# Graph attention with experts on one core: transposing the probabilities by DMA instead of on TensorE

## The chip, the cores and the metric

The kernel runs on one core of one Trainium2 chip. The metric is the device time of one execution in microseconds. The kernel before takes 2109.16 us (median of three runs, 2107.65 to 2109.99).

## What is computed

A block of graph attention with 8 heads over 2048 nodes of 256 features, and behind it a mixture-of-experts layer. All inputs are float32.

```
x  = x + gnn(layernorm(x), adj)          # x: (2048, 256), adj: (2048, 2048), mostly zeros
x  = x + ffn(layernorm(x))

gnn: q, k, v = (x @ Wq), (x @ Wk), (x @ Wv), each reshaped to (8, 2048, 256)
     a   = softmax(where(adj == 0, -1e6, q @ k.T / 16 + 2 * adj))   # per head, 2048 x 2048
     out = where(adj == 0, 0, a) @ v                                # per head, 2048 x 256
     return concat(heads) @ Wout                                    # (2048, 2048) @ (2048, 256)
ffn: two of eight experts are picked by the mean row; each is gelu(x @ w1 + b1) @ w2 + b2
```

The reshape is a plain one, so a head's q, k and v come from 256 rows of x only, and each of those rows gives 8 positions of the head. Precision is kept with float16 pairs: a float32 operand is split in a high float16 part and the remainder, and a product takes three matmuls (high by high, high by low, low by high; `three`, L458 to L464).

## The kernel before, in words

A **head** is the loop body of `head` on every engine; 8 heads follow one another. A head has two parts.

1. **Projections** (`project`). In 8 blocks of 256 positions, TensorE (PE) makes K, Q, V and V times this head's rows of Wout ("vo"). A block is 48 matmuls 256 columns wide. ScalarE (ACT) copies each PSUM bank to the high part (`copy_proj`, L693) and VectorE (DVE) subtracts to make the low part (`split_proj`, L878).
2. **16 row tiles** of 128 rows by 2048 columns, each in 4 groups (one PSUM bank of 512 columns each). For each tile:
   - `scores` (PE): 4 groups of 6 matmuls, 512 columns wide, into banks 0 to 3.
   - `bias_half` (DVE, L889, twice a tile): logits = scores + 2 * bias, with the running row maximum. The 1 MB of bias of a tile comes by DMA from DRAM, where the first head stored it; `negmax` (L895) is the negated maximum.
   - `exp_row` (ACT, L697): the exponential in place over 2048 columns, with the row sum.
   - `transpose_probs` (PE, L519): per group 4 transposes of 128x128 float32 through the identity matrix into bank 4 or 5.
   - `copy_pT` (ACT, L703) and `split_pT` (DVE, L900): high and low float16 parts of the transposed group, read from PSUM.
   - `weigh` (PE, L530 and L532): per group 4 pairs of matmuls against `vo`, 512 and 256 columns wide.
   - `copy_out` (ACT, L708), `row_scale` and `add_rows` (DVE, L905 to L916): the tile's result is divided by the row sum and added to `rows`.

The order is written out by hand. On PE, group g of tile i is followed by the transposes of the group six groups behind it and then by `weigh` of the group eight groups (two tiles) behind it. Each engine works its list in order; semaphores tie the lists together. At a head's end the last two tiles have their transposes and weighed sums without any scores beside them, and the next head's projections come after that.

The DMA queue of SyncE (SP) holds all data transfers. In the first head, DVE makes the mask of a tile (`mask`, L923), GpSimd (POOL) adds adj to it (L399), and SP stores the result in DRAM (L327) and fetches the next adj tile (L328). In the other heads SP only loads the bias of the tile two ahead (L342), as soon as `negmax` of the tile in the same buffer is there.

The experts' layer (from L636 on) comes after the heads and is not changed but for the place of two of its buffers.

## Time and profile before

| | |
|---|---|
| median of 3 runs | 2109.16 us |
| span of the profiled execution, first to last instruction | 2107.3 us |
| PE busy | 2077.0 us, 99% |
| DVE busy | 1195.5 us, 57% |
| ACT busy | 828.0 us, 39% |
| POOL busy | 131.6 us, 6% |
| DMA, mean | 81 GB/s |

The page shows one profiled execution. Its device time is not listed apart from the three runs, so its span of 2107.3 us stands for it, 1.9 us under the median. PE's busy time counts an instruction from its start to a modelled end, and neighbouring matmuls overlap in it; what a matmul costs is read from the distance between the starts of neighbours.

### The profile page before, as it was taken

How to read it: one execution, taken by the hardware profiler on the slowest of the kernel's cores; microseconds unless marked ns; L12 is line 12 of the kernel's file. 1: busy time of each engine (PE TensorE's matmuls, PEld its weight loads, DVE VectorE, ACT ScalarE, POOL GpSimd, SP SyncE). 2: the span in 40 equal slices, each digit the busy share in tenths (PEclk: the TensorE clock that was granted, in tenths of full speed). 3: DMA queues.
4: the chain of work that ended last, by engine and by line, in shares of the span. 5: the costliest groups of instructions: out<-in, count | busy, mean ns of one | idle time of the engine just before them, and what ended most of it. 6: DMA issues, size and time to landing. Idle time of an engine off the chain costs nothing.

```text
span 2107.3 us, 40612 instructions
## 1 busy us (share of the span) xinstructions
PE 2077.0 (99%) x13521; PEld 1363.9 (65%) x13521; DVE 1195.5 (57%) x2358; ACT 828.0 (39%) x1270; POOL 131.6 (6%) x80
## 2 busy tenths in 40 slices
PE   7999999999999999999999999999999999998999
PEld 6566676667666676667666676667666676665666
DVE  7766655555555555555555555555545556666644
ACT  5433444344433444344433343344334343334322
POOL 1444200000000000000000000000000000011200
PEclk9999999999999999999999999999999999999999
DMA  6644202221222202221222202221222102222000
GB/s 209 236 163 171 108 24 100 80 80 45 80 80 80 84 21 100 80 80 45 80 80 81 83 21 98 80 80 45 80 80 89 71 26 94 80 80 81 11 10 21
DMA packets 37278, 170.21 MB, mean 81 GB/s; under 512 B 3444, under 2 KB 15750, under 8 KB 18822
## 3 DMA queue, kind: packets, MB, share of 16 engines
q1 hardware_dynamic: 37254, 169.90, 22.3%
q8 instruction: 14, 0.23, 0.0%
q14 instruction: 10, 0.08, 0.0%
HBM read 151.01 MB, written 18.87 MB: 81 GB/s over the span
## 4 chain that ended last, share of the span: by engine, by line
PE 97%; DVE 2%; issue 1%; ACT 0%; POOL 0%; DVEq 0%; POOLq 0%; ACTq 0%
PE psum L530 21%; PE psum L462 18%; PE psum L464 18%; PE psum L463 18%; PE psum L532 11%; PE psum L519 11%; DVE w_parts L816 0%; DVE pT_lo L1079 0%; PE psum L471 0%; DVE wo_lo L816 0%; DVE pT_hi L1077 0%; DVE w_parts L822 0%; DVE bias L923 0%; DVE vo L878 0%; DVE vT_lo L878 0%
## 5 line engine op out<-in xcount | busy, mean ns | idle before, releaser
L530 PE MATMUL psum<-vo,pT_hi 128*128 128x512 f16 x2048 | 692.9, 379 | 0.2
L703 ACT ACTIVATE pT_hi<-psum 128x512 f16<-128x512 f32 x512 | 301.7, 594 | 784.3 <-PE psum L519 783.9
L532 PE MATMUL psum<-vo,pT_lo 128*128 128x256 f16 x2048 | 558.2, 273 | 0.0
L900 DVE TENSOR_TENSOR pT_lo<-psum,pT_hi 128x512 f16<-128x512 f32 x512 | 352.6, 690 | 356.4 <-ACT pT_hi L703 356.3
L462 PE MATMUL psum<-k_mem,q_mem 128*128 128x512 f16 x1024 | 388.5, 379 | 0.0
L463 PE MATMUL psum<-k_mem,q_mem 128*128 128x512 f16 x1024 | 388.3, 379 | 0.0
L464 PE MATMUL psum<-k_mem,q_mem 128*128 128x512 f16 x1024 | 388.3, 379 | 0.0
L530 PEld LDWEIGHTS psum<-vo,pT_hi 128*128 128x128 f16 x2048 | 200.4, 98 | 183.9 <-DVE pT_lo L900 1.6
L519 PEld LDWEIGHTS psum<-ident,logits 128*128 128x128 f32 x2048 | 253.5, 141 | 93.9 <-DVE pT_lo L900 1.9
L519 PE MATMUL psum<-ident,logits 128*128 128x128 f32 x2048 | 305.9, 273 | 0.0
L697 ACT ACTIVATE logits<-logits,negmax 128x2048 f32<-128x2048 f32 x128 | 255.4, 1995 | 63.5 <-DVE negmax L895 63.5
L889 DVE CUSTOM_DVE_ANT_0 logits<-psum,bias,max_a 128x1024 f32<-128x1024 f32 x128 | 164.2, 1283 | 173.6 <-PE psum L464 173.6
L532 PEld LDWEIGHTS psum<-vo,pT_lo 128*128 128x128 f16 x2048 | 200.4, 98 | 23.0
L462 PE MATMUL psum<-xT_hi,w_parts 128*128 128x256 f16 x768 | 211.3, 275 | 2.0 <-DVE xT_lo L872 2.0
L463 PE MATMUL psum<-xT_lo,w_parts 128*128 128x256 f16 x768 | 211.2, 275 | 0.0
L464 PE MATMUL psum<-xT_hi,w_parts 128*128 128x256 f16 x768 | 211.1, 275 | 0.0
L889 DVE CUSTOM_DVE_ANT_0 logits<-psum,bias 128x1024 f32<-128x1024 f32 x128 | 156.6, 1224 | 81.5 <-PE psum L464 76.0
L464 PEld LDWEIGHTS psum<-k_mem,q_mem 128*128 (+1 forms) x1024 | 100.2, 98 | 121.2 <-issue 0.5
L462 PEld LDWEIGHTS psum<-k_mem,q_mem 128*128 (+1 forms) x1024 | 100.3, 98 | 119.3 <-issue 0.3
L463 PEld LDWEIGHTS psum<-k_mem,q_mem 128*128 (+1 forms) x1024 | 100.3, 98 | 72.4 <-issue 0.3
L392 POOL TENSOR_TENSOR ln_r<-ln_v,minus_half 128x1 f32<-128x1 f32 (+1 forms) x24 | 14.4, 598 | 1635.8 <-DVE ln_v L835 1635.8
L399 POOL TENSOR_TENSOR bias<-bias,adj_raw 128x2048 f32<-128x2048 f32 x16 | 88.6, 5535 | 137.6 <-DVE bias L923 137.6
(116 smaller groups left out, 1940.3 us busy)
## 6 DMA issues: line engine op xcount, KB each, us to landing
bias<-bias_tiles SPq DMA_DIRECT2D x112, 1024.0 KB, 4.8
adj_raw<-in_adj SPq DMA_DIRECT2D x16, 1024.0 KB, 6.8
bias_tiles<-bias SPq DMA_DIRECT2D x16, 1024.0 KB, 4.8
x_raw<-in_x SPq DMA_DIRECT2D x8, 256.0 KB, 2.7
rows<-in_x SPq DMA_DIRECT2D x2, 1024.0 KB, 8.6
logits<-in_L_ffn_w SPq DMA_DIRECT2D x8, 256.0 KB, 3.7
bias<-in_L_ffn_w SPq DMA_DIRECT2D x8, 256.0 KB, 6.5
logits<-in_L_gnn_Wk SPq DMA_DIRECT2D x3, 512.0 KB, 13.4
```

What stands on the lines that cost most here:

```text
L392: nc.gpsimd.tensor_tensor(ln_r[:, cols], ln_v[:, cols], minus_half[:, cols], ALU.pow).then_inc(ln_steps, 1)
L399: nc.gpsimd.tensor_tensor(by_position(bias[:, k]), by_position(bias[:, k]), by_column(adj_raw[:, k]), ALU.add).then_inc(bias_made, 1)
L462: nc.tensor.matmul(o, a_hi, b_hi, start=first, stop=False)
L463: nc.tensor.matmul(o, a_hi, b_lo, start=False, stop=False)
L464: return nc.tensor.matmul(o, a_lo, b_hi, start=False, stop=last)
L519: mm = nc.tensor.transpose(pT_bank(g, last_tile)[:, b * P:(b + 1) * P], logits[:, par, g * BANK + b * P:g * BANK + (b + 1) * P], ident[:])
L530: nc.tensor.matmul(bank(OUT0 + par), pT_hi[:, g, sl], vo[:, t].rearrange("p a d -> p (a d)"), start=(t == 0), stop=False)
L532: mm = nc.tensor.matmul(bank(OUT0 + par)[:, D:2 * D], pT_lo[:, g, sl], vo[:, t, 0], start=False, stop=(t == NT - 1))
L697: nc.scalar.activation(logits[:, par], logits[:, par], ACT.Exp, bias=negmax[:, par:par + 1], scale=1.0, accum_out=rowsum[:, par:par + 1]). ...
L703: nc.scalar.activation(pT_hi[:, g], pT_bank(g, last_tile), ACT.Copy).then_inc(pT_hi_ready, 1)
L889: nc.vector.tensor_tensor_reduce(logits[:, par, cols], psum[:, 2 * half:2 * half + 2].rearrange("p b n -> p (b n)"), bias[:, par, cols], 2 ...
L900: nc.vector.tensor_tensor(pT_lo[:, g], pT_bank(g, last_tile), pT_hi[:, g], ALU.subtract).then_inc(pT_split, 1)
```

## The change

The probabilities are no longer transposed on PE. ACT makes the high part of a half tile in row layout, from the exponentials in SBUF (`copy_p`, 128x1024), DVE subtracts for the low part (`split_p`), and both lie side by side as `p16[:, q]`, 128 partitions by 2048 float16 values. SP then issues one `dma_start_transpose` per half, which writes 16 blocks of 128x128 to `pT`: 8 of high parts, 8 of low parts. Two halves a tile, 256 in all.

- `weigh` of a group stands ten groups behind the scores instead of eight (`LAG = 10`).
- The bias loads go from SP's queue to ACT's.
- `weigh` of the last groups of a head stands between the K and Q blocks of the next head (`project_kq`). V and vo follow after the scores of the next head's first two tiles (`project_v`, `project_o`), with V in three buffers. The first head keeps the old `project`.
- The blocks of the later heads are written out in full; before they were a loop of four turns.
- In the last head the tail of the weighed sum stands between the transposes of the second layernorm's rows (`x2_group`).

```diff
+LAG = 10
+        p16 = sb("p16", [P, 2, 2, HALF], F16)
+        pT = sb("pT", [P, PT_SLOTS, 2 * HALF // P, P], F16)
...
+            def transpose_half(half, par, q):
+                slot = 2 * par + q
+                sp.wait_ge(p_split, half + 1)
+                sp.wait_ge(pT_used, 2 * half + 2)
+                own_wait(sp)
+                sp.dma_start_transpose(pT[:, slot], p16[:, q].rearrange("p a n -> p (a n)")).then_inc(pT_loaded[slot], 16)
...
-            def transpose_probs(g, par, group, last_tile=False):
-                if not last_tile:
-                    pe.wait_ge(pT_split, group + 1)
-                for b in range(4):
-                    mm = nc.tensor.transpose(pT_bank(g, last_tile)[:, b * P:(b + 1) * P],
-                                             logits[:, par, g * BANK + b * P:g * BANK + (b + 1) * P], ident[:])
-                mm.then_inc(pT_ready, 1)
...
+            def head(h, first, last):
...
+                    step_weigh(h - 1, NT - 2, -2)
+                    step_weigh(h - 1, NT - 2, -1)
+                    pe.wait_ge(xT_split, h + 1)
+                    for i in range(KQ):
+                        project_kq(h, i)
+                        if i % 2 == 1 and i < 12:
+                            step_weigh(h - 1, NT - 2, i // 2)
+                    step_weigh(h - 1, NT - 2, 6)
+                    step_weigh(h - 1, NT - 2, 7)
+                    pe.wait_ge(proj_split, base + KQ)
+                for j in range(8):
+                    step_scores(h, 0, j)
+                if not first:
+                    pe.wait_ge(wo_split, NWO)
+                    for kind, c in VO:
+                        if kind == "v":
+                            project_v(h, c)
+                        else:
+                            project_o(h, c)
+                step_scores(h, 0, 8)
+                step_scores(h, 0, 9)
...
+                with pe.Fori(1, NT // 2 - 1) as pair:
+                    for j in range(2, 10):
+                        step_scores(h, 2 * pair, j)
+                        step_weigh(h, 2 * pair, j - LAG)
...
+            def load_bias(t, par, stored=False):
+                if stored:
+                    act.wait_ge(bias_stored[par], 8 * NT)
+                own_wait(act)
+                act.dma_start(bias[:, par], bias_dram[t]).then_inc(bias_loaded[par], 16)
+
+            def copy_p(h, v, par, q):
+                if h is not None:
+                    act.wait_ge(pT_loaded[2 * (1 - par) + q], h * (8 * NT) + 8 * v + 8 * par)
+                nc.scalar.activation(p16[:, q, 0], logits[:, par, q * HALF:(q + 1) * HALF], ACT.Copy).then_inc(p_hi_ready, 1)
...
+            def slot(h, v, par, loads, stored=False):
+                exp_row(1 - par, h * NT + v - 1)
+                if loads is not None:
+                    load_bias(loads, 1 - par, stored)
+                for q in range(2):
+                    probs(h, v - 1, 1 - par, q)
+                copy_out(1 - par, h * NT + v - 3)
...
+            def split_p(h, v, par, q):
+                dve.wait_ge(p_hi_ready, h * (2 * NT) + 2 * v + q + 1)
+                nc.vector.tensor_tensor(p16[:, q, 1], logits[:, par, q * HALF:(q + 1) * HALF], p16[:, q, 0],
+                                        ALU.subtract).then_inc(p_split, 1)
...
+            def slot(h, v, par, first, last, masked):
+                if masked:
+                    mask(v + 1, 1 - par, True)
+                split_p(h, v - 1, 1 - par, 0)
+                if last and not (isinstance(v, int) and v == 3):
+                    second_norm(v - 4, par)
+                add_bias(h, v, par, 0, first)
+                split_p(h, v - 1, 1 - par, 1)
+                finish(h, v - 3, 1 - par, last)
+                row_scale(1 - par, h * NT + v - 1)
+                add_bias(h, v, par, 1, first)
```

**PE, the loop over pairs of tiles.** A step is the scores of a group (`psum<-k_mem,q_mem`) and the weighed sum of an older group. Before:

```order
L464 MATMUL psum<-k_mem,q_mem 128x512
L517 REGISTER_ALU
L519 MATMUL psum<-ident,logits 128x128 [waits pT_split]
L519 MATMUL psum<-ident,logits 128x128 x3
L530 MATMUL psum<-vo,pT_hi 128x512 [waits pT_split]
L532 MATMUL psum<-vo,pT_lo 128x256
```

Now, at the same place:

```order
L499 MATMUL psum<-k_mem,q_mem 128x512
L560 MATMUL psum<-vo,pT 128x512 [waits pT_loaded1]
L562 MATMUL psum<-vo,pT 128x256
L560 MATMUL psum<-vo,pT 128x512
L562 MATMUL psum<-vo,pT 128x256
```

The four transposes of a step are gone, and the first matmul of a half now waits for the half's DMA (`pT_loaded`) where it waited for DVE (`pT_split`).

**SP, the loop over the heads after the first.** Before, one bias load for each tile:

```order
L342 ISA [waits negmax_ready]
L342 DMA bias<-bias_tiles 128x2048
L340 REGISTER_ALU
L342 ISA [waits negmax_ready]
L342 DMA bias<-bias_tiles 128x2048
```

Now, two transposes for each tile (a tile is shown):

```order
L325 ISA [waits p_split]
L327 DMA_TRANSPOSE pT<-p 128x16x128 [waits pT_used]
L324 REGISTER_ALU
L325 ISA [waits p_split]
L327 DMA_TRANSPOSE pT<-p 128x16x128 [waits pT_used]
```

**ACT, the slot of one tile in the same loop.** `p<-logits` is `copy_p`. Now:

```order
L764 ACTIVATE logits,rowsum<-logits,negmax 128x2048 [waits negmax_ready]
L772 ISA
L772 DMA bias<-bias_tiles 128x2048
L810 REGISTER_ALU
L777 ISA [waits probs_ready]
L778 ACTIVATE p<-logits 128x1024 [waits pT_loaded2]
L778 ACTIVATE p<-logits 128x1024 [waits pT_loaded3]
L786 ISA
L787 REGISTER_ALU [waits pT_used]
L788 ACTIVATE out_lo<-psum 128x256 [waits rows_added]
```

The bias load stands behind the exponential, four copies from PSUM of 128x512 have become two from SBUF of 128x1024, and a copy waits until the same half of the tile before it has been transposed.

## Rows read from the trace of the kernel before

**Rows 1.** The page: busy time, slices, and the chain that ended last by line.

```profile
PE 2077.0 (99%) x13521; PEld 1363.9 (65%) x13521; DVE 1195.5 (57%) x2358; ACT 828.0 (39%) x1270; POOL 131.6 (6%) x80
PEclk9999999999999999999999999999999999999999
...
PE psum L530 21%; PE psum L462 18%; PE psum L464 18%; PE psum L463 18%; PE psum L532 11%; PE psum L519 11%; DVE w_parts L816 0%; DVE pT_lo L1079 0%; PE psum L471 0%; DVE wo_lo L816 0%; DVE pT_hi L1077 0%; DVE w_parts L822 0%; DVE bias L923 0%; DVE vo L878 0%; DVE vT_lo L878 0%
```

**Rows 2.** Windows: window, length, busy times; PEclk, DMA share, GB/s close each row.

```profile
76.00:125.00 49.00, 49.00 (x294) 29.90 (x293) 33.58 (x58) 18.69 (x28) 27.11 (x5) 1.00 0.50 178
350.00:399.00 49.00, 49.00 (x293) 29.70 (x291) 25.82 (x56) 18.57 (x28) 0.00 (x0) 1.00 0.23 86
313.23:549.83 236.60, 236.56 (x1543) 155.36 (x1541) 126.60 (x252) 94.01 (x145) 0.69 (x1) 1.00 0.20 72
```

**Rows 3.** The chain in time, second and third head: start, us, what.

```profile
345.72 0.44 PE psum L519 x4
348.75 0.44 PE psum L519 x4
...
549.83 0.87 PE psum L519 x8
...
786.41 0.87 PE psum L519 x8
```

**Rows 4.** Timeline of PE in the third head: start, us, line, operation, tiles.

```profile
551.83 0.60 PE L519 MATMUL psum<-ident,logits 128*128 128x128 f32 x4
552.27 0.38 PE L530 MATMUL psum<-vo,pT_hi 128*128 128x512 f16 x1
552.48 0.27 PE L532 MATMUL psum<-vo,pT_lo 128*128 128x256 f16 x1
552.59 0.38 PE L530 MATMUL psum<-vo,pT_hi 128*128 128x512 f16 x1
...
553.57 0.38 PE L462 MATMUL psum<-k_mem,q_mem 128*128 128x512 f16 x1
```

**Rows 5.** Groups by form: ACT and DVE work per tile, block and half.

```profile
L703 ACT ACTIVATE pT_hi<-psum 128x512 f16<-128x512 f32 x512 | 301.7, 594 | 784.3 <-PE psum L519 783.9
L697 ACT ACTIVATE logits<-logits,negmax 128x2048 f32<-128x2048 f32 x128 | 255.4, 1995 | 63.5 <-DVE negmax L895 63.5
L708 ACT ACTIVATE out_lo<-psum 128x256 f32<-128x256 f32 x128 | 49.2, 384 | 99.5 <-PE psum L532 99.5
L713 ACT ACTIVATE w_parts<-logits 128x1024 f16<-128x1024 f32 x8 | 8.4, 1049 | 3.4 <-DMA logits<-in_L_gnn_Wv 3.4
...
L900 DVE TENSOR_TENSOR pT_lo<-psum,pT_hi 128x512 f16<-128x512 f32 x512 | 352.6, 690 | 356.4 <-ACT pT_hi L703 356.3
L889 DVE CUSTOM_DVE_ANT_0 logits<-psum,bias,max_a 128x1024 f32<-128x1024 f32 x128 | 164.2, 1283 | 173.6 <-PE psum L464 173.6
L878 DVE SCALAR_TENSOR_TENSOR vT_lo<-psum,vT_hi 128x512 f16<-128x512 f32 x64 | 44.2, 691 | 20.1 <-ACT vT_hi L693 20.1
L816 DVE SCALAR_TENSOR_TENSOR w_parts<-logits,w_parts 128x1024 f16<-128x1024 f32 x8 | 14.1, 1764 | 0.6 <-ACT w_parts L713 0.6
L816 DVE SCALAR_TENSOR_TENSOR w_parts<-bias,w_parts 128x1024 f16<-128x1024 f32 x4 | 4.9, 1226 | 0.9 <-ACT w_parts L713 0.9
```

**Rows 6.** DMA issues: destination, source, queue, count, KB each, median us to landing.

```profile
bias<-bias_tiles SPq DMA_DIRECT2D x112, 1024.0 KB, 4.8
...
logits<-in_L_gnn_Wout SPq DMA_DIRECT2D x3, 512.0 KB, 3.7
out_rows<-rows SPq DMA_DIRECT2D x6, 256.0 KB, 2.8
...
out_rows<-rows SPq DMA_DIRECT2D x4, 128.0 KB, 2.1
```

**Rows 7.** Timeline of SP's queue in the first head.

```profile
81.20 0.35 SPq L327 DMA_DIRECT2D bias_tiles<-bias  x1
```

**Rows 8.** Waits of PE: engine, line, waited for, us in total, times, longest.

```profile
PE psum L462 <- DVE vT_lo L878: 5.9, 3, 3.5
PE psum L462 <- issue: 3.6, 1, 3.6
```

More of the change, by code:

```diff
@@ L749, in head @@
[L749 to L760 removed]
+                    copy_xT(XT0, xT_hi[:], h + 1)
@@ new lines, in head @@
+                if not first:
+                    load_bias(2, 0)
+                for q in range(2):
+                    probs(h, 0, 0, q)
+                if not first:
+                    copy_block(h, vo_block("v", 0))
+                exp_row(1, h * NT + 1)
+                if not first:
+                    load_bias(3, 1)
+                    copy_block(h, vo_block("v", 1))
+                    copy_block(h, vo_block("v", 2))
+                probs(h, 1, 1, 0)
+                if not first:
+                    copy_block(h, vo_block("o", 0))
@@ new lines, in head @@
+                probs(h, 1, 1, 1)
+                if not first:
+                    for i in range(vo_block("o", 0) + 1, PROJ):
+                        copy_block(h, i)
+                slot(h, 3, 1, None if first else 4)
+                with act.Fori(2, NT // 2 - 1) as pair:
+                    for k2 in range(2):
+                        slot(h, 2 * pair + k2, k2, None if first else 2 * pair + k2 + 1)
+                slot(h, NT - 2, 0, None if first else NT - 1)
+                slot(h, NT - 1, 1, None if last else 0, first)
@@ L774, in _ @@
             head(H - 1, False, True)
-            for g in range(4, 8):
-                copy_x2T(g)
+            last_outputs()
+            copy_x2T(7)
             act.wait_ge(gate_steps, 4)
@@ new lines, in add_bias @@
+            def add_bias(h, v, par, half, first):
+                u2 = h * (2 * NT) + 2 * v
+                if first:
+                    there = bias_made, v + 1
+                else:
+                    there = bias_loaded[par], h * (8 * NT) + 8 * v + (16 - 8 * par - 8 * NT)
+                bias_half(half, par, u2, there)
+            def slot(h, v, par, first, last, masked):
[9 more added lines that the diff above has]
+                add_bias(h, v, par, 1, first)
@@ L978, in head @@
                 else:
[L979 to L983 removed]
+                    split_xT(XT0, xT_hi[:], xT_lo[:], h + 1)
+                    split_p(h - 1, NT - 1, 1, 0)
+                    split_p(h - 1, NT - 1, 1, 1)
+                    finish(h - 1, NT - 3, 1, False)
@@ L984, in head @@
+                    row_scale(1, h * NT - 1)
+                    for i in range(8):
+                        split_block(h, i)
+                    finish(h - 1, NT - 2, 0, False)
+                    for i in range(8, KQ):
+                        split_block(h, i)
+                    finish(h - 1, NT - 1, 1, False)
+                add_bias(h, 0, 0, 0, first)
+                add_bias(h, 0, 0, 1, first)
                 if first:
                     mask(2, 0, True)
-                bias_half(0, 1, u2 + 2, bias_there(1, 1))
@@ L1003, in head @@
+                slot(h, 3, 1, first, last, first)
+                with dve.Fori(2, NT // 2 - 1) as pair:
+                    for k2 in range(2):
+                        slot(h, 2 * pair + k2, k2, first, last, first)
                 if not last:
                     head_stats(h + 1)
-                split_pT(2, at + 2)
-                row_scale(0, u3 + 3 * (NT - 2))
-                split_pT(3, at + 3)
-                split_pT(0, at + 4, True)
-                if last:
-                    second_norm(NT - 3, 1)
@@ L1011, in head @@
-                split_pT(1, at + 5, True)
+                slot(h, NT - 2, 0, first, last, first)
                 if not last:
                     head_rows(h + 1)
-                finish(NT - 2, 0)
-                split_pT(2, at + 6, True)
-                row_scale(1, u3 + 3 * (NT - 1))
-                split_pT(3, at + 7, True)
-                if last:
-                    second_norm(NT - 2, 0)
-                    for g in range(4):
-                        split_x2T(g)
-                else:
-                    split_xT(PT0, xT_hi[:], xT_lo[:], h + 2)
```

453 lines of the change are left out of this document (253 added, 200 removed).

## The prediction

> **What bounds the kernel now.** I read the page first. PE is busy 99% of the span at full granted clock, no other engine is above 57%, and the chain that ended last lies on PE's matmul lines almost throughout: 21% on the wide weighed sum, 18% on each of the three product lines, 11% on the narrow weighed sum, 11% on the transposes L519 [rows 1]. A window of 49 us in the tile loop has PE busy for all 49, and so has a whole head of 236.6 us but for 0.04 [rows 2]. So in the tile loop nothing is waited for; time leaves the kernel only with PE's work, and whatever stalls PE is added in full.
>
> Durations of PE are misleading (a transpose shows 273 ns), so I take distances. A step recurs every 3.03 us, its four transposes are 0.44 us of the chain [rows 3], and the timeline agrees: they start at 551.83 and the next matmul at 552.27 [rows 4]. A 512-column matmul is 0.21 us and a 256-column one 0.11 us (552.27, 552.48, 552.59). A step is 1.29 scores, 0.44 transposes and 1.30 weighed sum, a tile four steps, 12.13 us. Sixteen tiles are 194 us of the head's 236.6 us; 8 blocks of 48 matmuls at 0.11 us are the other 42.
>
> **The change, part by part.**
>
> *Transposes off PE.* 8 heads x 16 tiles x 4 groups are 512 steps, each 0.44 us shorter: -225.3 us. A step becomes 2.59 us, a tile 10.37 us. This holds if everything else of a tile fits in 10.37 us.
>
> *ACT.* A tile costs 18.57 us over 49/12.13 = 4.04 tiles, 4.6 us [rows 2]. Four copies of 0.594 us go, two of 1.05 us (the 128x1024 copy from SBUF) come [rows 5], and a DMA issue of about 0.35 us, as SP's took [rows 7]: 4.7 us. Hidden by PE's 10.37; if it weren't, it would be ACT's exponential that PE waits for.
>
> *DVE.* 25.82/4.04 = 6.4 us a tile. Four splits of 0.690 go (2.8 us), two of 128x1024 from SBUF come. The nearest rows are 1.23 and 1.76 us [rows 5]; with 1.23, the one without the crowd of the start, DVE has 6.1 us, with 1.76 7.1 us. In the first head it has 33.58/4.04 = 8.3 us, up to 9.0 us. Nothing on PE's path in any case.
>
> *The crossbar DMA.* The trace has none, so I bound it. A half is 128 x 4 KB = 0.52 MB, the size of the Wout load, landed in 3.7 us [rows 6]. The engines move 86 GB/s at a share of 0.23 [rows 2], 374 GB/s when all are busy: 1.4 us of engine time a half is the lower end. Rows of 1 KB cost more: from 128 KB to 256 KB landing grows by 0.7 us, which is 8 pieces on each of 16 engines, 88 ns a piece. If the crossbar takes 256-byte pieces at that price each, a half is 128 pieces an engine, 11.2 us: the upper end. I take 2.3 us of engine time, from 3.7 us to landing less the 1.4 us that the small transfers take beside their bytes (2.1 - 0.7), because size and source rows of 4 KB are nearest to that row. Two halves and the bias (0.23 x 12.13 = 2.8 us) are then 7.4 us of the 10.37: hidden. The bias load keeps two tiles of notice on ACT's queue.
>
> For the crossbar alone the Trainium skill has two figures that speak for opposite ends. "DMA: Bandwidth & Descriptors" (Latency and other measured facts) gives 261 GB/s for a strided DMA transpose; by it a half would be an estimated 2.0 us and the sum the same. "VectorE: DVE Perf Modes" (The three transpose paths) gives 1309 ns for one 128x128 by the crossbar and advises TensorE where PSUM will do; if its price held block after block, a half would be an estimated 21 us. That is the third rival below. No row of this case shows either.
>
> *Latency.* From a tile's last scores to the weighed sum of its first group are seven steps, 18.1 us. In them lie the second bias half 1.3 and `negmax` 0.15, the exponential with its row sum 2.2, a copy 1.05, a split 1.23, and some 0.5 for handing over: 6.4 us. So 11.7 us are left for landing of the first half; the second has more, being wanted two steps later. Tighter is the copy of the next tile into the same `p16` half: it comes 10.37 us after this one, 8.0 us after this split is done. Landing of 3.7 us, or 7 us beside a bias load, fits in both. LAG of ten is therefore enough.
>
> *First head.* SP's queue now holds mask stores, adj loads and transposes in one line. A store stands before the transposes of the tile ahead of it, but the mask is made at the start of a slot and the probabilities at its end, so it is not waited for. The engines are the matter: share 0.50 [rows 2] is 6.1 us a tile, with 2 x 2.3 it is 10.7 against 10.37. That costs 0.3 us x 16 = 5 us.
>
> *Head borders.* The weighed sum between K and Q blocks costs the same matmuls in another place: 0. It gives ACT and DVE cover (0.6 and 0.69 us a block against 1.29 on PE) while they finish the last tile. But after the scores of the next head's first two tiles, PE goes to V at once, while ACT has the exponentials and copies of both tiles to do. The third V block waits for the split of the first, which on DVE stands behind both splits of tile 0 and a bias half. Laying out the orders with the durations above, PE is there about 2 us early, and handing over adds some: 2.5 us for each of 7 borders, +18 us. Ends: 0 and 6 us each (all of exponential, two copies and two splits, 6.6 us, uncovered). The gaps of the old first head, 5.9 us for the V split [rows 8], stay.
>
> *Tail.* The last tile's weighed sum stands behind 3 older groups, 4 more and the first transposes of the second norm, about 10 us; its half lands at about 10 us. 0, at worst +3.
>
> *Sum.* 2107.3 - 225.3 + 18 + 5 = 1905.0 us of span; with the 1.9 us between this span and the median of the runs, **1907 us**. The likeliest case's own range, with borders from 0 to 6 us and the first head from 0 to 15, is 1884 to 1942.
>
> **The rivals.**
>
> 1. *The gain is cut: the DMA engines or the borders fill up.* If a half takes 4.0 us of engine time, a tile is 2 x 4.0 + 2.8 = 10.8 us, 0.43 us over PE, 112 tiles +48 and the first head +60: about 2000 us. Or PE fetches instructions at each turn of the now long head body: one "issue" gap of 3.6 us exists, at a change of section [rows 8], 7 to 14 of them are +25 to +50, 1932 to 1957 us. Against the second: a head's turn before cost nothing of 236.6 us [rows 2]. For the first: no row shows the crossbar. Chance 0.17.
> 2. *No net change:* a half at 4.5 us or so eats the whole gain, or the transposes wait so on the bias that both lose. It would give 2100 to 2113 us; a narrow target. Chance 0.01.
> 3. *Slower: the crossbar works piece by piece or block by block.* It decides from a half of (12.13 - 2.8)/2 = 4.7 us on, when a tile of DMA work is longer than a tile of PE work was. At half the upper end, 5.6 us, a tile is 14.0 us: 128 x (14.0 - 12.13) = +239, about 2350 us. At 11.2 us it is 25.2 us, +1673, about 3780 us. For it: 256-byte pieces are smaller than anything in the rows, and 88 ns a piece of 1 KB is a real price. Against it: pieces of 1 KB (88 ns) and the 374 GB/s of 8 KB rows (350 ns a piece an engine) show that a piece costs mostly by its bytes. Chance 0.12.
>
> **How the numbers follow.** The forecast has 0.70, cut gain 0.17, no change 0.01, slower 0.12. 0.2% is 4 us, about what a measurement of this kernel can tell. Faster by more: 0.87; within: 0.01; slower: 0.12. Since the slower case lies far off, the range leaves it out, and so it takes in most of the cut gain: 1884 to 1990 us. Its lower end is a crossbar and borders that cost nothing.
>
> **What would show it.** L519 is gone; the step on PE is 2.59 us and a head about 211 us instead of 236.6. PE stays above 97% busy; waits on `pT` are near nothing; the DMA share in the loop goes from 0.23 to near 0.7. The transposes of a half land in 3 to 7 us. PE's waits at L497 (V blocks, on the splits) sum to some 18 us at seven borders. It is wrong if the weighed sum L560 waits for DMA in every tile (rival 1 or 3), if the head loop shows gaps on "issue" (rival 1), or if a transpose shows much more than 4 us between starts.

## The result, and the profile after

The changed kernel takes **2004.42 us** (median of four runs, 2001.36 to 2007.86), 0.9504 of the time before, with a 95% interval of 0.949 to 0.9518. It is faster by 105 us, where 202 us were forecast; it lies 97 us above the forecast and outside the range. The profiled execution has a span of 1999.2 us, 108.1 us under the 2107.3 of before. So the 225.3 us of transposes left, and 117.2 us came in: that wants explaining.

The page of the changed kernel: busy times, granted clock and DMA share in 40 slices, the chain that ended last, the two halves of the new path, and the transposes. They answer to [rows 1], [rows 5] and [rows 6].

```profile
PE 1883.7 (94%) x11473; PEld 1130.6 (57%) x11473; DVE 1216.1 (61%) x2102; ACT 799.4 (40%) x1014; POOL 133.4 (7%) x80
...
PEclk9899899999999999999999999999999999998999
DMA  6788773788358835884488636883488356663000
...
PE 70%; DVE 12%; issue 10%; ACT 4%; DMA 3%; ACTq 1%; DVEq 0%; POOL 0%; SPq 0%; POOLq 0%
...
L1014 DVE TENSOR_TENSOR p<-logits,p 128x1024 f16<-128x1024 f32 x256 | 373.1, 1460 | 346.4 <-ACT p L778 346.2
...
L778 ACT ACTIVATE p<-logits 128x1024 f16<-128x1024 f32 x256 | 257.7, 1050 | 39.5 <-DMA pT<-p 25.0
...
bias<-bias_tiles ACTq DMA_DIRECT2D x112, 1024.0 KB, 4.8
...
pT<-p SPq DMA_TRANSPOSE x256, 4.4
```

PE was idle for 30.3 us of the span before (2107.3 - 2077.0) and is now for 115.5 (1999.2 - 1883.7). DVE, though busy for only 61%, has 12% of the chain. The mean of a split is 1.46 us, where a quiet one is 1.22: some of the 256 are much longer than the others.

The windows tell where. I take the moment at which PE transposes the next head's normalised rows (`x_norm`), which comes once a head, and the start of the experts' layer. Before, the first head, the six middle ones and the last (the columns are those of [rows 2]):

```profile
11.00:257.75 246.75, 240.79 (x1520) 156.40 (x1521) 177.39 (x281) 104.70 (x158) 89.28 (x17) 0.98 0.47 170
257.75:1677.29 1419.54, 1419.34 (x9242) 932.03 (x9241) 759.54 (x1513) 565.36 (x871) 4.14 (x6) 1.00 0.20 73
1677.29:1930.24 252.95, 244.89 (x1604) 162.15 (x1603) 159.68 (x391) 100.63 (x157) 19.72 (x31) 0.99 0.17 61
```

After, the same three stretches, and 50 us of the tile loop:

```profile
11.00:271.53 260.53, 217.04 (x1186) 121.66 (x1187) 226.28 (x231) 95.81 (x119) 91.07 (x17) 0.91 0.75 217
271.53:1552.91 1281.38, 1260.59 (x7706) 755.73 (x7705) 729.79 (x1326) 545.51 (x681) 4.14 (x6) 0.99 0.65 160
1552.91:1821.97 269.06, 233.44 (x1426) 139.77 (x1425) 161.09 (x372) 100.80 (x131) 19.67 (x31) 0.98 0.54 130
850.00:900.00 50.00, 50.00 (x272) 26.36 (x271) 29.41 (x58) 22.23 (x25) 0.69 (x1) 1.00 0.84 206
```

The marker stands in the changed kernel ahead of 13.0 us of PE work that was before it (nine groups of weighed sum at 1.30 us and one of scores at 1.29 have moved behind it). With that put right, and a saving of 28.2 us a head (16 x 4 x 0.44):

| stretch | expected change | seen | time that came in |
|---|---|---|---|
| first head | -28.2 - 13.0 = -41.2 | +13.8 | **55 us** |
| six middle heads | -169.0 | -138.2 | **31 us**, 5.1 a head |
| last head and tail | -28.2 + 13.0 = -15.2 | +16.1 | **31 us** |

In the loop itself PE is busy for all of 50 us: there the change does what was forecast. The 117 us are in the first head, at the borders and in the last head. PE's waits by cause, which answer to [rows 8]:

```profile
PE psum L497 <- DVE max_a L1003: 44.2, 20, 3.8
PE psum L497 <- DVE vT_lo L1020: 23.3, 13, 2.6
...
PE psum L497 <- DVE max_b L1003: 6.2, 2, 4.0
...
PE psum L560 <- DMA pT<-p: 2.8, 2, 2.0
```

`max_a` is the first bias half of a tile: scores wait for a PSUM bank that DVE has not emptied. Of the 44.2 us, 28.9 are in the first head and 15.3 in the last. The crossbar, on which I put all my doubt, is waited for by PE for 2.8 us in all.

### The profile page after: what moved, and what is told of

Same layout as the page of the kernel before. It is cut to its first block, busy times and chain, and to the rows that moved or that the text cites. A ratio compares the mean times of both kernels' runs of the same rounds, so it can differ in the third digit from the quotient of the medians.

```text
span 1999.2 us, 32712 instructions
## 1 busy us (share of the span) xinstructions
PE 1883.7 (94%) x11473; PEld 1130.6 (57%) x11473; DVE 1216.1 (61%) x2102; ACT 799.4 (40%) x1014; POOL 133.4 (7%) x80
## 4 chain that ended last, share of the span: by engine, by line
PE 70%; DVE 12%; issue 10%; ACT 4%; DMA 3%; ACTq 1%; DVEq 0%; POOL 0%; SPq 0%; POOLq 0%
PE psum L560 17%; PE psum L497 15%; PE psum L499 15%; PE psum L498 15%; PE psum L562 9%; DVE p L1014 3%; DMA pT<-p 3%; DVE logits L1003 3%; ACT p L778 2%; ACT logits L764 1%; DVE rows L1037 1%; DVE out_sum L1033 1%; DVE w_parts L930 0%; DVE stats L940 0%; ACTq L772 0%
## 5 line engine op out<-in xcount | busy, mean ns | idle before, releaser
L560 PE MATMUL psum<-vo,pT 128*128 128x512 f16 x2048 | 698.9, 382 | 2.8 <-DMA pT<-p 2.8
L1014 DVE TENSOR_TENSOR p<-logits,p 128x1024 f16<-128x1024 f32 x256 | 373.1, 1460 | 346.4 <-ACT p L778 346.2
L562 PE MATMUL psum<-vo,pT 128*128 128x256 f16 x2048 | 561.5, 274 | 0.0
L497 PE MATMUL psum<-k_mem,q_mem 128*128 128x512 f16 x1024 | 392.0, 383 | 51.8 <-DVE max_a L1003 44.2
L560 PEld LDWEIGHTS psum<-vo,pT 128*128 128x128 f16 x2048 | 201.7, 98 | 243.3 <-issue 8.3
L778 ACT ACTIVATE p<-logits 128x1024 f16<-128x1024 f32 x256 | 257.7, 1050 | 39.5 <-DMA pT<-p 25.0
L562 PEld LDWEIGHTS psum<-vo,pT 128*128 128x128 f16 x2048 | 201.6, 98 | 71.1 <-issue 1.9
L497 PE MATMUL psum<-xT_hi,w_parts 128*128 128x256 f16 x768 | 212.4, 277 | 25.6 <-DVE vT_lo L1020 23.3
L402 POOL TENSOR_TENSOR ln_r<-ln_v,minus_half 128x1 f32<-128x1 f32 (+1 forms) x24 | 15.3, 639 | 1427.9 <-DVE ln_v L949 1427.9
L497 PEld LDWEIGHTS psum<-xT_hi,w_parts 128*128 128x128 f16 (+1 forms) x768 | 76.1, 99 | 45.6 <-DVE vT_lo L1020 27.3
L903 ACT ACTIVATE adj_raw<-psum,b1T 128x512 f32<-128x512 f32 x64 | 44.0, 687 | 116.2 <-PE psum L499 116.1
```

Of the source, the lines that this page charges most:

```text
L497: nc.tensor.matmul(o, a_hi, b_hi, start=first, stop=False)
L560: nc.tensor.matmul(bank(OUT0 + par), pT[:, slot, at], vo[:, t].rearrange("p a d -> p (a d)"), start=(t == 0), stop=False)
L562: mm = nc.tensor.matmul(bank(OUT0 + par)[:, D:2 * D], pT[:, slot, 8 + at], vo[:, t, 0], start=False, stop=(t == NT - 1))
L778: nc.scalar.activation(p16[:, q, 0], logits[:, par, q * HALF:(q + 1) * HALF], ACT.Copy).then_inc(p_hi_ready, 1)
L903: nc.scalar.activation(hid[:, n % 2], bank(n % 2), ACT.Gelu, bias=b1T[:, n:n + 1], scale=1.0 / W_SCALE).then_inc(gelu_ready, 1)
L1014: nc.vector.tensor_tensor(p16[:, q, 1], logits[:, par, q * HALF:(q + 1) * HALF], p16[:, q, 0], ALU.subtract).then_inc(p_split, 1)
```

## Where the first head's time went

DVE's timeline in the first head, and POOL's beside it:

```profile
168.64 2.05 DVE L1044 TENSOR_SCALAR bias<-adj_raw 128x2048 f32<-128x2048 f32 x1 [0.33 <-issue]
171.65 5.72 DVE L1014 TENSOR_TENSOR p<-logits,p 128x1024 f16<-128x1024 f32 x1 [0.96 <-ACT p L778]
177.30 1.21 DVE L1003 CUSTOM_DVE_ANT_0 logits<-psum,bias 128x1024 f32<-128x1024 f32 x1
...
178.44 1.22 DVE L1014 TENSOR_TENSOR p<-logits,p 128x1024 f16<-128x1024 f32 x1
```

```profile
170.77 5.53 POOL L409 TENSOR_TENSOR bias<-bias,adj_raw 128x2048 f32<-128x2048 f32 x1 [8.78 <-DVE bias L1044]
```

One split takes 5.72 us and the next, of the same form, 1.22. The long one begins 0.9 us after POOL's add of adj has begun (170.77 to 176.30) and ends some 1 us after it: it looks as if DVE got nothing done while POOL's instruction ran, and then did its own 1.2 us. No wait is shown; the instruction just seems long. Before the change the tile loop did not feel it: DVE's splits there read the transposed group from PSUM, and `add_rows`, which reads SBUF twice, fell between the adds (0.48 us in every tile of the first head). But the same thing stood in the trace of before at the start, in DVE's and POOL's timelines:

```profile
39.04 5.58 DVE L816 SCALAR_TENSOR_TENSOR w_parts<-logits,w_parts 128x1024 f16<-128x1024 f32 x1
...
45.75 1.21 DVE L816 SCALAR_TENSOR_TENSOR w_parts<-logits,w_parts 128x1024 f16<-128x1024 f32 x1
```

```profile
38.01 5.54 POOL L399 TENSOR_TENSOR bias<-bias,adj_raw 128x2048 f32<-128x2048 f32 x1 [31.77 <-DVE bias L923]
```

These are of the eight whose mean, 1.76 us, stands in [rows 5].

Theory A: POOL's add holds a DVE instruction that reads two operands from SBUF. Theory B: DVE is short of time, or the DMA engines (share 0.75 here) are. Three runs move the add, and one puts it where none was.

### pool_waits: the add begins after the splits

```diff
+            def add_adj(t, k, splits):
+                pool.wait_ge(mask_made, t + 1)
+                if splits is not None:
+                    pool.wait_ge(p_split, splits)
...
+                    add_adj(2 * c + k, k, 4 * c + 2 * k - 2)
```

> From the fourth tile of the first head on, POOL's add of adj waits until both splits of the tile two before are done; nothing else is changed. Theory: the split p<-logits,p, whose operands all lie in SBUF, stands still while POOL's 5.5 us add runs (5.4 to 5.7 us instead of 1.22), and that is what makes a tile of the first head 14.2 us. Then the splits fall to 1.2 us each, the tile of the first head to about 10.4 us, PE's waits on the bias halves there vanish, and the kernel gains some 13 x 3.8 = 50 us: about 1955 us. Rival: the splits are slow because the DMA engines write SBUF at a share of 0.81 at that time (mask store, adj load, transposes). That traffic per tile stays, so the splits stay at 5 us and the time within 5 us of 2004.

Measured: 2008.97 us (2007.11 to 2011.79), 0.9529 of before [0.9513, 0.9545]: no gain. The trace of DVE says why:

```profile
174.33 1.22 DVE L1021 TENSOR_TENSOR p<-logits,p 128x1024 f16<-128x1024 f32 x1 [0.96 <-ACT p L785]
...
177.75 0.42 DVE L1040 TENSOR_TENSOR out_sum<-psum,out_lo 128x256 f32<-128x256 f32 x1
178.41 5.37 DVE L1044 SCALAR_TENSOR_TENSOR rows<-out_sum,rinv,rows 128x256 f32 x1 [0.23 <-DVE out_sum L1040]
```

```profile
177.98 5.51 POOL L410 TENSOR_TENSOR bias<-bias,adj_raw 128x2048 f32<-128x2048 f32 x1 [9.19 <-DVE p L1021]
```

The splits are 1.22 us, and the hold has gone to the next instruction with two SBUF operands, `add_rows`: 5.37 us in place of 0.48. PE's wait moved with it, to `max_b` (37.9 us). The miss says more than a hit: what is held is a kind of instruction, not the split.

The Trainium skill, "SBUF — State Buffer" (Who interferes with whom), states this: a VectorE instruction with two SBUF inputs and a GpSimd instruction that reads SBUF exclude each other for the whole of the first one, while VectorE with at most one SBUF input, outside the modes that use both of its ports, does not meet it. The rows agree for the first half: 5.72 against 1.22, 5.37 against 0.48.

### pool_window: the add begins where no two-operand instruction follows

POOL waits for `add_rows`, and in the first head DVE's slot does both splits and `finish` first, then both bias halves and the mask.

```diff
-                    pool.wait_ge(mask_made, 2 * c + k + 1)
...
+                    add_adj(2 * c + k, k, (rows_added, 2 * c + (k - 1)))
...
-                add_bias(h, v, par, 0, first)
+                if not first:
+                    add_bias(h, v, par, 0, first)
...
+                if first:
+                    add_bias(h, v, par, 0, first)
```

> In the first head, the three DVE instructions of a slot that read two tensors from SBUF (both splits and the addition to rows) stand together, with the first bias half behind them, and POOL's add of adj waits for them (for the rows of tile t-4). Theory: DVE holds back any instruction with two SBUF operands while a POOL instruction runs, as pool_waits showed for the splits and then for rows<-out_sum,rinv,rows. From the addition to rows to the next split are about 6 us now, more than POOL's 5.53. Then no DVE instruction of the loop is stretched, a tile of the first head is 10.4 us, and the time is 2004 - 13 x 3.8 - some 8 us of clock = about 1947 us. Rival: POOL and DVE hold each other back whatever the operands (the bias halves, with one operand in PSUM and one in SBUF, are stretched as well), or the first head is bound by its DMA traffic (share 0.81): a tile stays above 13 us and the time above 1990 us.

Measured: 1969.40 us (1965.70 to 1973.67), 0.9333 [0.9315, 0.9351]: 35 us less, where 57 were expected, though POOL, DVE and the DMA engines have the same work as before. The marker of the first head came at 236.95 us instead of 271.53. So it was the meeting of the two and not the amount of work. One thing is still held:

```profile
162.13 1.23 DVE L1010 CUSTOM_DVE_ANT_0 logits<-psum,bias 128x1024 f32<-128x1024 f32 x1 [0.20 <-issue]
...
165.08 4.16 DVE L1051 TENSOR_SCALAR bias<-adj_raw 128x2048 f32<-128x2048 f32 x1
169.17 1.21 DVE L1021 TENSOR_TENSOR p<-logits,p 128x1024 f16<-128x1024 f32 x1
```

```profile
161.81 5.54 POOL L410 TENSOR_TENSOR bias<-bias,adj_raw 128x2048 f32<-128x2048 f32 x1 [5.36 <-DVE rows L1044]
```

The bias half, which reads PSUM and one operand of SBUF, runs inside the add and takes 1.23, but the mask, which reads one tensor from SBUF, takes 4.16 us where it takes 2.05 alone: it ends 1.9 us after the add's end, as if it began there. By the rule of the page of the Trainium skill just named, a VectorE instruction with one SBUF input is free unless it runs in a mode that uses both ports. The bias half agrees; the mask agrees only if it is in such a mode, which no run shows.

The cure is not whole. With 41.2 us saved the marker would stand at 257.75 - 41.2 = 216.6 us, and it is 20 us behind that. The held mask lies in every tile there, and the DMA share from 140 to 200 us is 1.06; no run separates these two.

### dve_adds_adj: DVE does the add itself, POOL none

```diff
-                    nc.gpsimd.tensor_tensor(by_position(bias[:, k]), by_position(bias[:, k]),
-                                            by_column(adj_raw[:, k]), ALU.add).then_inc(bias_made, 1)
...
+                nc.vector.tensor_tensor(by_position(bias[:, par]), by_position(bias[:, par]),
+                                        by_column(adj_raw[:, par]), ALU.add).then_inc(bias_made, 1)
```

> In the first head DVE adds adj itself, right behind the mask, and POOL does nothing there. Theory: DVE's closed chain of a slot is 9.7 us with 3.35 us of waiting in it; mask and addition are 2.05 + about 2.3 us, 1.1 us more than the wait, so a tile is about 10.8 us against 14.2: 13 x 3.4 = -44 us and some clock, about 1953 us. Rival: it is DVE's total work in the first head that counts (8.3 us a tile before this, now 10.6), so that the tile comes to 12 us or more and the time stays above 1975 us.

Measured: 1989.74 us, 0.9438 [0.9418, 0.9458]: 15 us less. No split is long now, but the add is dearer than I took it (2.3 us):

```profile
L1042 DVE TENSOR_TENSOR bias<-bias,adj_raw 128x2048 f32<-128x2048 f32 x16 | 62.3, 3891 | 2.4 <-DVE bias L1038 1.7
```

With 3.9 us of it a DVE slot is 12.6 us, over PE's 10.37 and with hardly a gap in it. So both marks of the rival are met (12 us or more, over 1975 us): in this run DVE's own work bounds the first head. In the changed kernel it did not, for there a slot was 14.2 us with less work in it: DVE was given 62 us more to do, and the kernel still became faster once nothing was held.

### pool_noise: the hold made where there was none

POOL adds `adj_raw` to itself in twelve tiles of each of six heads, 72 times. The sum is not used.

```diff
+                with pool.Fori(0, 6) as c:
+                    for k in range(2):
+                        pool.wait_ge(p_split, 2 * (h * NT) + 4 * c + 2 * k + 2)
+                        pool.wait_ge(noise_made, 12 * h + 2 * c + (k - 11))
+                        own_wait(pool)
+                        nc.gpsimd.tensor_tensor(adj_raw[:, 0], adj_raw[:, 1], adj_raw[:, 1], ALU.add).then_inc(noise_made, 1)
```

> The changed kernel, and in heads 2 to 7 POOL adds two resident SBUF tensors of 128x2048 in each of the first 12 tiles, beginning when the tile's second split is done; nobody waits for it and nothing else is changed. Theory: the next DVE instruction with all operands in SBUF, rows<-out_sum,rinv,rows, is held until POOL ends (about 5 us instead of 0.48), the closed chain of 9.7 us becomes 14.3 us, and the kernel loses 72 x 3.9 = 280 us: about 2285 us. Rival: the hold in the first head comes from the first head's own traffic or from both engines touching the bias buffers; POOL's idle add then costs nothing, 2004 us within 10.

Measured: 2133.59 us (one run), 129 us more than without it, and slower than the kernel before the change.

```profile
911.65 3.65 DVE L1046 SCALAR_TENSOR_TENSOR rows<-out_sum,rinv,rows 128x256 f32 x1 [0.22 <-DVE out_sum L1042]
```

```profile
911.42 3.60 POOL L421 TENSOR_TENSOR adj_raw<-adj_raw 128x2048 f32<-128x2048 f32 x1 [9.40 <-DVE p L1023]
```

The sign and the place are as theory A has them, and DVE's and PE's own work is unchanged. The size is less than half of what I expected: an add whose rows lie in one piece takes 3.60 us and not 5.53, so `add_rows` loses 3.2 us (3.65 - 0.48) of which the loop's slack takes 0.7; tiles then follow by 13.0 us, 2.6 over the old pitch. Of a head's twelve adds two fall beside the border and hold no `add_rows` there. Ten held tiles are 26 us; the last three tiles of the head follow by 9.5 to 9.8 us and win some of it back, so heads follow by 236.0 us instead of 213.6, which is 134 us in six.

### Why a hold of 4 us costs 4 us a tile

DVE's slot in the quiet loop of the changed kernel:

```profile
862.34 1.28 DVE L1003 CUSTOM_DVE_ANT_0 logits<-psum,bias,max_a 128x1024 f32<-128x1024 f32 x1 [0.71 <-PE psum L499]
...
863.67 0.15 DVE L1009 TENSOR_SCALAR negmax<-max_b 128x1 f32<-128x1 f32 x1
867.20 1.23 DVE L1014 TENSOR_TENSOR p<-logits,p 128x1024 f16<-128x1024 f32 x1 [3.37 <-ACT p L778]
...
872.72 1.28 DVE L1003 CUSTOM_DVE_ANT_0 logits<-psum,bias,max_a 128x1024 f32<-128x1024 f32 x1 [0.72 <-PE psum L499]
```

A slot is 10.38 us from one start to the next. DVE works for 6.1 of them, as forecast. But the 3.37 us in the middle are no slack: DVE made `negmax`, ACT needs it for the exponential (2.2), then copies (1.05), and only then can DVE split. The closed chain DVE, ACT, DVE is 9.66 us long, and **0.72 us** is all that is left, not the 10.37 - 6.1 = 4.3 that busy time suggests. A hold of 4.5 us in that chain makes a tile 14.2 us, which is what the first head shows.

## The last head: norm_in_wait

Here the changed kernel puts the second layernorm's work of each tile (`second_norm`) between the first split and a bias half, inside the same chain. The slot was 12.33 us, 1.96 over PE's. The rivals were DVE's total work, something in the tail, and the transfers. POOL's small add in the layernorm is none: in the changed kernel's last head no single split is above 1.3 us. The experiment moves the work to the start of the slot, into the 3.4 us in which DVE waits for ACT:

```diff
-                split_p(h, v - 1, 1 - par, 0)
...
+                    tile_stats(h, v - 4, par, True)
                     second_norm(v - 4, par)
+                split_p(h, v - 1, 1 - par, 0)
```

> In the last head, DVE's second layernorm of a tile (statistics and scaling, some 2.7 us) moves from between the bias halves and splits to the start of the slot, where DVE waits 3.35 us for ACT's exponential and copy. Theory: DVE's slot is a closed chain (split, bias half, split, rows, bias half, negmax, exponential, copy) of 9.7 us, and what is put inside it lengthens the tile while what fits in the 3.35 us is free. The last head's tile goes from 12.33 to about 10.4 us and the kernel gains 12 x 1.95 = 23 us: about 1980 us. Rival: the last head's tile is bound by DVE's total work or by something in the tail; then moving work inside the slot changes nothing, 2004 us within 5.

Measured: 1980.72 us (1976.58 to 1984.89), 0.9388 [0.9368, 0.9407]: 23.7 us less. Windows in the last head, of the changed kernel and of this one:

```profile
1657.62:1682.29 24.67, 23.23 (x126) 12.06 (x125) 15.56 (x38) 8.73 (x11) 2.55 (x4) 1.00 0.69 170
```

```profile
1657.00:1707.00 50.00, 50.00 (x271) 26.36 (x270) 37.84 (x92) 22.18 (x25) 7.83 (x10) 1.00 0.84 206
```

PE is busy for all of 50 us, with the same DVE work and with more of it in each microsecond (37.84 in 50 against 15.56 in 24.67), and with a higher DMA share (0.84 against 0.69): shown as a matter of place in the chain, not of amount.

## The borders

At a border PE waits twice, for two different V splits; this is the second of seven:

```profile
538.04 0.28 PE L497 MATMUL psum<-xT_hi,w_parts 128*128 128x256 f16 x1 [1.94 <-DVE vT_lo L1020]
...
548.71 0.28 PE L497 MATMUL psum<-xT_hi,w_parts 128*128 128x256 f16 x1 [2.64 <-DVE vT_lo L1020]
```

The first is the forecast one; it is 1.94 us at six of the borders and 1.82 at the last, where the layout of the orders gave 2. The second is 0.23 to 2.64 us where the trace shows one, six times of seven. It comes from ACT, which stands still with V copies behind it:

```profile
545.45 1.06 ACT L778 ACTIVATE p<-logits 128x1024 f16<-128x1024 f32 x1 [3.86 <-DMA pT<-p]
```

At a border tile 1 follows tile 0 by some 6 us instead of 10.4, so the copy wants its half of `p16` back while the transpose still runs. The transposes and bias loads of two tiles are bunched there (the DMA share is 1.10 from 537 to 541 us), and the chain that ended last has a piece of 8.16 us on `pT<-p`. All V waits together are 23.3 us. In the stretch of the six middle heads PE's busy time is 20.8 us short of the window (1281.38 - 1260.59); the rest of the 31 us lies in its busy time, at a clock of 0.99 where it was 1.00.

### border_split and late_half

border_split has DVE split V block 0 before tile 0's probabilities. late_half does this and also puts tile 1's second copy and split behind the V and vo blocks up to `v5`, on ACT and on DVE:

```diff
+                if not first:
+                    split_block(h, vo_block("v", 0))
...
-                    for i in range(KQ, KQ + VT_SLOTS):
+                    for i in range(KQ + 1, KQ + VT_SLOTS):
```

```diff
-                    copy_block(h, vo_block("o", 0))
+                    for i in range(vo_block("o", 0), vo_block("v", 5) + 1):
+                        copy_block(h, i)
```

> At the borders DVE splits the first V block before the second half of tile 0's probabilities instead of behind it. Theory: the 1.94 us (and 1.2 us) that PE waits at each border for a V split come from DVE's order; one split of 1.22 and row_scale 0.3 less in front of it take off about 1.5 us per border, with the clock behind it some 2: 7 x 1.5 to 2 = 10 to 14 us, about 1992 us. Rival: the V block's split is late because of ACT's copy, then nothing changes.

> border_split, and also the copy and split of the second half of tile 1 stand behind the blocks up to the sixth V block instead of behind the first vo block. Theory: at a border tile 1 follows tile 0 by 6 us, not by 10.4, so the second copy into the same p16 half waits on ACT for a transpose that lands 8 us after its issue, and the V splits queued behind it hold PE for 2.6 us (3.7 us with border_split). Behind the blocks that wait costs nothing: 4 us less at each of 7 borders and a little clock, 2004 - 28 to 35 = about 1972 us. Rival: PE is late for another reason, the V blocks then wait for vo copies or the weighed sum of tile 1 for its late half; the time stays above 1995 us.

Measured: border_split 2011.06 us, 0.9536 [0.952, 0.9552]; late_half 1983.39 us (1976.07 to 1986.15), 0.9398 [0.9379, 0.9417]. Curing the first wait alone gains nothing: it falls to 0.55 us and the second, now at all seven borders, is 1.8 to 3.7, since PE only comes earlier to the same landing. With both, what is left of the `vT_lo` waits at L1020 before is

```profile
PE psum L497 <- DVE vT_lo L1021: 3.7, 7, 0.6
```

and the time falls by 21 us, where 32 were expected. The second move was not run without the first, so what it gives alone is open.

### lag8 and tail_first

lag8 sets `LAG` to 8, as before the change. tail_first does all of the last tile's weighed sum ahead of the next head's K and Q blocks, where it was dealt out between them.

```diff
-LAG = 10
+LAG = 8
```

```diff
-                    step_weigh(h - 1, NT - 2, -2)
-                    step_weigh(h - 1, NT - 2, -1)
+                    for k in range(-2, 8):
+                        step_weigh(h - 1, NT - 2, k)
```

> The weighed sum stands eight groups behind the scores instead of ten. Theory: in the loop of heads 2 to 7 the slack is large enough (transposes land 4.4 us after their issue, and two steps less leave 6.5 us), so the loop tile stays at 10.38 us; at the borders two groups less lie between the last scores and the K blocks, so PE may wait there for the split of x by up to 2 us. 2004 us within 15 us. Rival: ten groups are needed; the first weighed sum of each half waits for its DMA in each tile, by 1 us or more, and the kernel is over 100 us slower.

> The last ten groups of a head's weighed sum stand before the next head's K and Q blocks instead of between them. Theory: the matmuls are the same, but the last tile's halves are then wanted about 9 and 12 us after its last scores, while exponential, copy, split and landing take 6.4 + 4.4 us for the first half and 2.3 us more for the second: PE waits some 2 to 4 us at each of 6 or 7 borders, with slower clock behind it: 2004 + 15 to 30 us. Rival: the place of the tail costs nothing, 2004 us within 5.

Measured: lag8 2016.73 us, 0.956 [0.9544, 0.9576], 12 us more; a window of 50 us in its loop still has PE busy for all 50, so the two more groups of lag are worth nothing there. PE now waits for `pT` for 29.4 us in 14 places where it was 2.8, but twelve of these, 28.4 us, are in the first head, where DVE sets the tile: the waits on `max_a` there fall from 28.9 to 13.3 us and tiles follow by 14.2 us as before. What costs is the wait for the split of x at a head's start (`xT_lo`), 1.2 to 1.6 us at each of seven borders: from the second head on, heads follow by 215.3 us and not by 213.6. tail_first 2030.80 us, 0.9633 [0.9617, 0.9649], 26 us more:

```profile
PE psum L560 <- DMA pT<-p: 19.0, 11, 2.9
...
PE psum L497 <- DVE q_mem L1016: 10.3, 7, 1.5
```

Dealing the tail out between the blocks is thus worth 26 us, a little under 4 a border: it covers the last half's landing and DVE's splits of K and Q.

## The crossbar: double_transposes

To price what no row showed, each transpose of the heads 2 to 7 is followed by another of the same shape, from `wo_lo` into `adj_raw`; its output is not used.

```diff
+            def extra(q):
+                sp.dma_start_transpose(spare[q], wo_lo[:, 0:8].rearrange("p a n -> p (a n)")).then_inc(spare_loaded[q], 16)
...
+                    if again:
+                        sp.wait_ge(spare_loaded[q], 16 * unit + (16 - 16 * NT))
+                        own_wait(sp)
+                        extra(q)
```

> In heads 2 to 7 every half's transpose is followed by a second one of the same size, from a constant source to a spare place that nobody reads. Theory: a half costs the DMA engines what the share of 0.84 in the loop says: (0.84 x 10.38 - 2.8) / 2 = 2.95 us. Four of them and the bias are 14.6 us a tile, 4.2 us over PE: 96 tiles x 4.2 = +405 us, about 2410 us. By the 2.3 us that the prediction took, a tile would be 12.0 us and the kernel +155 us, about 2160 us. Rival: the share counts waiting, the engines have room, and the kernel stays within 50 us of 2004.

Measured: 2261.92 us (one run). A head, from the third on, is about 257 us instead of 213.6, a tile about 13.1 (10.37 + 43.5/16); the starts of the bias halves in the loop are 13.2 us apart on the median. The transfers bound it now: ACT waits on `pT` before its copies, and PE too. A window, PE's row of waits and ACT's:

```profile
900.00:950.00 50.00, 40.70 (x212) 19.77 (x211) 21.98 (x41) 16.87 (x19) 0.00 (x0) 1.00 1.13 229
```

```profile
PE psum L573 <- DMA pT<-p: 72.5, 58, 5.6
```

```profile
ACT p L791 <- DMA pT<-p: 425.1, 95, 9.6
```

With the bias at 2.8 us, a half is (13.1 - 2.8)/4 = **2.6 us** of engine time, an estimate. The share of 0.84 in the changed kernel's loop gives 2.95 by the same sum, (0.84 x 10.37 - 2.8)/2; as a share of more than 1 is shown above, I trust the distance. It is what a half costs the line of transfers, not certainly the engines: SP's queue was held by its issues for 50.6 of the 54.7 us from 887.9 on, and no run separates the two. Either way two halves and a bias, 8.0 to 8.7 us, fit under 10.37.

## The cures together: window_norm and all_four

window_norm is pool_window with norm_in_wait; all_four adds late_half to it (border_split is part of that).

> Both single changes that helped, together: pool_window (first head) and norm_in_wait (last head). They touch different heads. If each takes away its own stretch of DVE's closed chain, the gains add: 1969.4 - 23.7 = about 1946 us. Rival: the stretches share something (the granted clock, the DMA traffic), and together they give clearly less, above 1955 us.

> pool_window, norm_in_wait and late_half together. If all gains add: 1946 - 30 = about 1916 us, against the 1907 us of the prediction. Rival: late_half gains nothing and this is 1946 us.

Measured: window_norm 1943.81 us (five runs), 0.9229 [0.9209, 0.925]; all_four **1922.48 us** (five runs, 1919.88 to 1924.68), 0.9119 [0.9106, 0.9131]. It is faster than both kernels, by 8.8% than the one before (2107.61 us, measured beside it). The gains of the single runs, 35.0 + 23.7 + 21.0 = 79.7 us, add up to what it shows, 81.9: the three causes stand apart. The page and PE's longest waits:

```profile
PE 1863.8 (97%) x11473; PEld 1123.2 (58%) x11473; DVE 1182.8 (62%) x2102; ACT 800.3 (42%) x1014; POOL 136.3 (7%) x80
PEclk9799999999999999999999999999999999998999
```

```profile
PE psum L513 <- DVE x_norm L972: 7.9, 1, 7.9
PE psum L504 <- DVE max_a L1011: 7.6, 11, 2.8
```

PE's busy time fell by 20 us (1883.7 to 1863.8) with the same 11473 matmuls. In the changed kernel's first head the granted clock is 0.91 where it was 0.98 before, and just ahead of the marker, after the last tiles with their gaps, PE's timeline has

```profile
269.87 0.63 PE L560 MATMUL psum<-vo,pT 128*128 128x512 f16 x1
...
271.21 0.38 PE L560 MATMUL psum<-vo,pT 128*128 128x512 f16 x1
```

The same matmul is 0.43 us from its neighbour in the first of these rows and 0.21 in the second (the starts go 269.44, 269.87, 270.30, and 271.21, 271.42 with its narrow partner): the lower of PE's two levels, 1.2 GHz, and then the upper, 2.4. So of the 117 us, 85 are PE's added idle time (115.5 - 30.3) and 32 are its busy time over 2077.0 - 225.3 = 1851.7. That these 32 follow from the gaps is read from the two falling together in all_four; no run held the gaps and changed the clock alone. A small part of them need not be clock: a matmul ahead of a gap counts up to its modelled end, 0.38 us, and not 0.21 to its neighbour.

## Right and wrong, point by point

- **Transposes off PE: right.** 225.3 us left; the loop's step is 2.59 us, PE is busy for all of 50 us at 850. With the three cures 185 of them reach the time (2107.6 to 1922.5); of the 40 left, 20 are in the first head, where they are not explained.
- **The crossbar: right in kind, a little low in size.** 2.3 us a half were taken, an estimate of 2.6 came; landing 4.4 us against 3.7. Hidden in the loop. Rivals 1 and 3 in this part did not come: the price a piece carried over from loads (11.2 us at the upper end) was far off. Rival 1 had about 2000 us, and 2004 came; that is luck in the main, for the cause that it priced, a half at 4.0 us, is not there (only the borders of its heading cost more than forecast, by 15 us), and its own terms add up to 2010 (1907 + 48 + 60 - 5). The figures of the Trainium skill, "DMA: Bandwidth & Descriptors" (Latency and other measured facts), gave an estimated 2.0 us, near and low; the 21 us from "VectorE: DVE Perf Modes" (The three transpose paths) do not hold for 16 blocks in one transfer, which take 2.6.
- **ACT and instruction fetch: right.** No "issue" gap recurs with the heads; the one of 3.4 us is the old one.
- **DVE, "Nothing on PE's path in any case": the step that failed, and the largest.** I compared DVE's busy time (8.3 to 9.0 us in the first head) with PE's 10.37. What counts is the closed chain DVE, ACT, DVE of 9.66 us, which leaves 0.72. Two things go into it:
  - *First head, forecast +5, came +55.* I named the DMA engines; it was POOL's add, which the cure shows for 35 of the 55. The row was in my hands: 1.76 us for a two-operand split in [rows 5], mean of eight, I put down to "the crowd of the start". Seven at 1.22 and one at 5.5 make that mean, and the chain of before has the one as a piece of 5.50 us on L816. The change turned splits that read PSUM into splits that read SBUF twice, and these meet the add in every tile.
  - *Last head, forecast 3 (its border), came +31.* The layernorm's 2.7 us in the slot I did not cost at all; taking them out of the chain gave back 23.7.
- **Borders: right in kind, half in size.** 2.6 us each were forecast, 5.1 came in each of the six middle heads. The wait laid out (2.0) was measured at 1.94. The copy into the same half of `p16` I checked only for the loop, with 8.0 us of slack; at a border that slack is gone, and a half that I had landing in 3.7 to 7 us took 8.16.
- **Latency and LAG: right** in the loop; with a lag of 8 it holds there too.
- **Tail: 0 to +3**, not separable from the last head's 31; the wait of 3.5 us for `max_b` ahead of the second norm's transposes lies there.
- **The signs it named:** head about 211 (213.6), PE over 97% busy (94%: wrong), DMA share near 0.7 (0.84 in the loop), V waits 18 us (23.3).

Set against the forecast, the three stretches are short by 50 (55 - 5), 15 (31 - 6 x 2.6) and 28 us (31 - 2.6), together the 94 us between the sum's 1905 and the span of 1999.2.

## What to carry to other kernels

Before calling an engine's new work hidden, add up the closed chain through it and the engines that it hands to and takes from within one turn, and compare that with the turn; busy share says nothing of it. When a mean in a table of groups is well above another of the same form, look for the one long instruction and see what ran on GpSimd at that time: a move of VectorE's operand from PSUM to SBUF can turn a harmless GpSimd instruction into a stall of its full length. And a cure at one wait may show nothing while another wait stands right behind it, so try them in pairs.

## What was not expected of the hardware

- A two-operand split in SBUF lasts 5.72 us beside a POOL add of 5.53, and 1.22 alone; `add_rows` 5.37 against 0.48. It is shown as a long instruction, not as a wait.
- The mask, with one tensor read from SBUF, is held as well: 4.16 us against 2.05.
- The same add of 128x2048 takes 5.53 us on POOL with strided rows, 3.60 with plain ones, and 3.89 on DVE with strided ones.
- A transpose of 128x2048 float16 values in one DMA takes an estimated 2.6 us of the transfers' time and lands in 4.4 us, up to 8.4 where two tiles' transfers are bunched.
